# A two-layer post-norm decoder on one core: each engine orders the steps of the second half by a table of its own

## The chip, the cores and the metric

The kernel runs on one core of a Trainium2 chip. The metric is the device time of one execution in microseconds (us), as the median of several runs. The engines are named as in the profile: PE (TensorE; PEld its weight loads), DVE (VectorE), ACT (ScalarE), POOL (GpSimd) and SP (SyncE, which here only issues DMAs). They run side by side and wait for each other through semaphores, and each works off its own list of instructions strictly in order.

## What is computed

The input is 32 sequences of 128 tokens with 128 features, with a context of 77 tokens each. Two decoder layers follow each other, with a LayerNorm after every sublayer:

```python
x = _layernorm(x + _L0_attn_ref(x, ...))        # causal attention, 16 heads, ALiBi bias
x = _layernorm(x + _L0_xattn_ref(x, ctx, ctx))  # attention over the 77 context tokens
x = _layernorm(x + _L0_ffn_ref(x, ...))         # 8 experts, the best 2 weighted by the gate
x = _layernorm(x + _L1_attn_ref(x, ...))        # linear attention, elu(q)+1 and elu(k)+1
x = _layernorm(x + _L1_xattn_ref(ctx, ctx, x))  # 5 sampled places of the context per head
x = _layernorm(x + _L1_ffn_ref(x, ...))         # relu squared, then 5 steps of a spiking unit
```

Everything is float32 outside the sampled attention, whose tables are split into three bf16 parts.

## The kernel before

The sequences are worked through in 8 groups of 4. `first(g, step)` issues what an engine does for a step of layer 0 (the "x" half) of group g, `second(g, step)` the same for layer 1 (the "y" half). `run` (L218) calls them in software pipelining: x of group 0 alone, then seven combined passes, each with x of group n beside y of group n-1, then y of group 7 alone. Both halves share every engine, but have PSUM banks of their own: 0 to 3 for x, 4 to 7 for y.

The steps of x in a pass are: `load`, `xT0`, `prep1`; 22 steps `("a1", i)` of the first attention (16 chunks of 4 heads; chunk i gets its scores S on PE in step i, its bias and row maximum on DVE in step i+1, the subtraction of the maximum on POOL, the exponential on ACT in i+2, its transposes PT in i+4 and its products PV in i+5; the division by the softmax sums stands on DVE at i = 9, 13, 17, 20, the LayerNorm at i = 21); `kv2`, `xT1`, `prep2`; 22 steps `("a2", i)` of the second attention, built alike but with the subtraction on DVE; `xT2`, `gates`; and 18 steps `("m", i)` of the experts, of which the even ones make the hidden layer of an expert (PE, Gelu on ACT) and the odd ones from 3 on its output (16 matmuls on PE, then L1078 on DVE). All but the last of these outputs use PSUM bank 3, so PE writes the next one only after DVE has read the one before.

The steps of y are: `xT3`, `kv4`, `elu`, `kvsum`, `kvmask`, `nd`, `ratio`, `y4`, `norm4`, `norm4b` (linear attention; `norm4` ends in the LayerNorm's moments, POOL computes the inverse deviation, and DVE scales in `norm4b`); `xT4`, `q5`, `off`, `scale5`, four steps `place` (L1110 on: DVE arithmetic on the sample positions), `uT`, and the heads. Step `("head", h)` compares the broadcast positions of head h with the key index on DVE (L1268, the "hit" matrix), multiplies on PE the hits of head h-1 with the tables (60 small bf16 matmuls, `gather`), weights that result on DVE in two halves (L1175) and adds pairs on POOL (L894). After each 4 heads come `score` (DVE, L1184 to L1188) and `mix` (an Exp on ACT, L773, then DVE, L1193 to L1200). Then `c5T`, `y5`, `norm5`, `norm5b`, `xT5`, `h6`, `square`, `y6`, five steps `spikes`, and `out`. Four steps `tab` make the sample tables for the group whose x half is under way.

The order of the work is one list, `ORDER`, which `schedule` (L139) makes: the x steps in their order, and behind each of them the y steps that a dictionary `after` names for it. Every engine walks through this same list and issues what it has in each step.

Of the kernel before, what the change touches and what calls it, by code (L numbers as in the profile page):

```python
# [14 lines left out]
P = 128  # L15
# [5 lines left out]
B = 4  # L21
# [62 lines left out]
LAST = NATT - 1  # L84
# [51 lines left out]
def schedule():  # L136

    after = {  # L140
# [6 lines left out]
        ("a2", 7): [("head", 5)], ("a2", 8): [("head", 6), ("mix", 0)], ("a2", 9): [("head", 7)],  # L147
        ("a2", 11): [("head", 8)], ("a2", 12): [("head", 9), ("score", 1)], ("a2", 13): [("head", 10)],
        ("a2", 14): [("mix", 1)], ("a2", 15): [("head", 11)], ("a2", 16): [("head", 12)],
        ("a2", 18): [("head", 13), ("score", 2)], ("a2", 19): [("mix", 2)], ("a2", 20): [("head", 14)],  # L150
        ("a2", LAST): [("head", 15)],
        "xT2": [("head", 16)], ("m", 0): [("score", 3)], ("m", 1): [("mix", 3)], ("m", 3): ["c5T"],
        ("m", 4): ["y5", "norm5"], ("m", 5): ["norm5b"], ("m", 6): ["xT5"], ("m", 7): ["h6"],
        ("m", 8): ["square", "y6", ("spikes", 0), ("spikes", 1)], ("m", 9): [("spikes", 2)],
        ("m", 10): [("spikes", 3)], ("m", 12): [("spikes", 4)], ("m", 13): ["out"],
    }
    beside = {
        "gates": ["gate_exp", "gate_shares"], ("m", 1): [("tab", 0)], ("m", 6): [("tab", 1)], ("m", 7): [("tab", 2)],
        ("m", 11): [("tab", 3)],
    }  # L160
    steps = ["load", "xT0", "prep1"] + [("a1", i) for i in range(NATT)]
    steps += ["kv2", "xT1", "prep2"] + [("a2", i) for i in range(NATT)]
    steps += ["xT2", "gates"] + [("m", i) for i in range(2 * NE + 2)] + ["end"]
    order = []
# [5 lines left out]
ORDER = schedule()  # L170


def decoder(nc, a, out):
    NB = a["x"].shape[0]
    G = NB // B
    with ExitStack() as ctx:  # L176
# [94 lines left out]
        masked = sb("masked", [P, NB])  # L271
# [35 lines left out]
        mv = sb("mv", [P, B, 2])  # L307
        pause = sb("pause", [P, 1])
        vare = sb("vare", [P, B])
        rs = sb("rs", [P, B])  # L310
# [27 lines left out]

        e4, t4, k4 = area(0, [2, T]), area(2 * T, [2, T]), area(4 * T, [B, D])
# [60 lines left out]
        def _(sp):  # L400
# [52 lines left out]
            run(sp, first, second)  # L453
# [3 lines left out]
        def _(pe):  # L457
# [224 lines left out]
            run(pe, first, second)  # L682

        @block.scalar
        def _(act):
# [97 lines left out]
            run(act, first, second)  # L783

        @block.gpsimd
        def _(pool):
# [42 lines left out]
            def inverse_deviation(g, var, done, n):  # L829
# [15 lines left out]
            def first(g, step):  # L845
# [15 lines left out]
                elif step[0] in ("a1", "a2"):  # L861
# [13 lines left out]
                    if i == LAST:  # L875
                        inverse_deviation(g, var_ready, rs_ready, s)
                elif step == "end":
                    inverse_deviation(g, var_ready, rs_ready, 3)

            def second(g, step):  # L880
                if step in ("norm4b", "norm5b", "out"):
                    inverse_deviation(g, var2_ready, rs2_ready, {"norm4b": 1, "norm5b": 2, "out": 3}[step])
# [482 lines left out]
```

## Time and profile before

| | us |
|---|---|
| median of 3 runs (1968.28 to 1971.03) | 1969.22 |
| time of the profiled execution | 1952.85 |
| its span | 1951.0 |
| PE busy | 1589.1 (81%) |
| DVE busy | 1406.8 (72%) |
| ACT, POOL busy | 668.6, 641.3 |
| combined passes | 7, of about 229 each |

The profile comes from one execution, from the first instruction to the last. Its busy times are averages over stages that differ, so the trace of one combined pass, from 883 to 1112 us, is what to read: first the waits of PE and DVE in each stage, then the order in which the instructions stand there. A wait that is printed as [2.11 <-ACT pv L715] is idle time of the engine right before the row, and behind the arrow stands what ended it.

### The profile page before, as it was taken

The page shows a single profiled execution, that of the slowest core. Times are in us where ns is not written, and L with a number is a line of the kernel's source. Part 1 is how long each engine was busy: PE and PEld are TensorE (multiplying, and loading weights), DVE is VectorE, ACT ScalarE, POOL GpSimd, SP SyncE. Part 2 cuts the span into 40 slices and gives each one's busy share as a digit, 9 for nine tenths or more (in the row PEclk, how much of TensorE's full clock was granted, in tenths as well). Part 3 has the DMA queues.
Part 4 walks back from the last instruction along what each step waited for, and adds up shares of the span by engine and source line. Part 5 has one row for each costly group of instructions (what it writes and reads, how often), then busy time and mean ns, then how long its engine had stood idle before and what let it go on. Part 6 is the DMA issues. An engine that isn't in the chain of part 4 may idle for free. (4 is left out here: it accounts for less than half of the span.)

```text
span 1951.0 us, 38505 instructions
## 1 busy us (share of the span) xinstructions
PE 1589.1 (81%) x15488; PEld 1231.8 (63%) x15488; DVE 1406.8 (72%) x3223; ACT 668.6 (34%) x1367; POOL 641.3 (33%) x914
## 2 busy tenths in 40 slices
PE   6779877997879979798798987899787987879353
PEld 4656667666666657676585666766576765767242
DVE  4534878678786778767786687867878677876585
ACT  4433422434233433334333343243423343333100
POOL 7301633034420544106431164304442063410031
PEclk9889978999789978899898998899878997989756
DMA  6000021000310012000220002100031001200040
GB/s 201 1 1 1 1 79 61 1 15 1 96 44 1 15 34 88 18 1 15 61 78 1 15 1 88 52 1 15 15 90 35 1 15 36 86 18 7 0 138 6
DMA packets 27558, 69.94 MB, mean 36 GB/s; under 512 B 3160, under 2 KB 14456, under 8 KB 27000
## 3 DMA queue, kind: packets, MB, share of 16 engines
q1 hardware_dynamic: 27384, 67.49, 11.3%
q8 instruction: 125, 2.05, 0.4%
q14 instruction: 49, 0.40, 0.1%
HBM read 64.73 MB, written 2.75 MB: 35 GB/s over the span
## 5 line engine op out<-in xcount | busy, mean ns | idle before, releaser
L459 PE MATMUL ps<-KM,qT 128*128 128x308 f32 (+1 forms) x512 | 244.0, 569 | 64.3 <-DVE Pq L977 37.2
L459 PE MATMUL ps<-pt,VM 96*128 96x128 f32 (+1 forms) x2048 | 290.5, 290 | 4.1 <-issue 4.1
L459 PEld LDWEIGHTS ps<-pt,VM 96*128 96x128 f32 (+1 forms) x2048 | 268.2, 205 | 7.6 <-issue 5.5
L894 POOL TENSOR_TENSOR scratch<-scratch 128x160 f32<-128x160 f32 x256 | 144.5, 578 | 383.0 <-DVE scratch L1175 382.2
L831 POOL TENSOR_TENSOR vare<-mv,power 128x4 f32<-128x4 f32 x48 | 9.7, 202 | 775.8 <-DVE mv L948 775.8
L459 PE MATMUL ps<-xT,w_fc 128*128 128x512 f32 x512 | 241.9, 611 | 25.2 <-ACT hT L750 25.2
L459 PEld LDWEIGHTS ps<-w_proj,hT 128*128 128x128 f32 x2048 | 235.9, 192 | 16.3 <-issue 16.3
L699 ACT ACTIVATE Pq<-Pq 128x512 f32<-128x512 f32 (+1 forms) x256 | 140.1, 547 | 304.3 <-POOL Pq L868 159.5
L459 PEld LDWEIGHTS ps<-tab,hit 80*128 80x128 bf16 x7680 | 215.0, 98 | 39.8 <-DVE hit L1268 22.5
L459 PE MATMUL ps<-tab,hit 80*128 80x32 bf16 x7680 | 216.6, 180 | 27.6 <-DVE hit L1268 20.3
L459 PE MATMUL ps<-w_proj,hT 128*128 128x128 f32 x2048 | 237.8, 275 | 0.0
L841 POOL TENSOR_TENSOR KM<-kT,early 128x512 f32<-128x512 f32 (+1 forms) x256 | 227.3, 897 | 16.8 <-PE ps L459 10.6
L750 ACT ACTIVATE hT<-ps 128x512 f32<-128x512 f32 x256 | 151.3, 597 | 233.2 <-PE ps L459 233.0
L503 PEld LDWEIGHTS ps<-early,Pq 128*77 128x77 f32 (+1 forms) x1024 | 128.6, 150 | 138.7 <-ACT Pq L699 70.7
L688 ACT COPY pt<-ps 128x512 f32<-128x512 f32 (+1 forms) x256 | 148.4, 580 | 187.2 <-PE ps L503 185.5
L503 PE MATMUL ps<-early,Pq 128*77 128x128 f32 (+1 forms) x1024 | 165.2, 286 | 53.9 <-ACT pt L688 39.3
L868 POOL TENSOR_TENSOR Pq<-Pq,mx 128x512 f32<-128x512 f32 x128 | 139.4, 1089 | 116.9 <-DVE mx L973 116.8
L459 PEld LDWEIGHTS ps<-xT,w_fc 128*128 128x128 f32 x512 | 86.9, 194 | 141.4 <-ACT hT L750 100.9
L459 PEld LDWEIGHTS ps<-KM,qT 128*128 128x128 f32 x512 | 86.7, 206 | 107.2 <-issue 65.3
L1175 DVE TENSOR_TENSOR scratch<-ps,w 128x320 f32<-128x320 f32 x256 | 117.1, 482 | 44.9 <-PE ps L459 44.6
L1078 DVE SCALAR_TENSOR_TENSOR xb<-ps,gw,xb 128x128 f32<-128x128 f32 x224 | 63.0, 344 | 95.0 <-PE ps L459 94.8
L1268 DVE TENSOR_SCALAR hit<-hit,keys 80x2560 bf16<-80x2560 bf16 x128 | 121.5, 949 | 9.0 <-DMA hit<-u_rows 8.9
(158 smaller groups left out, 2156.4 us busy)
## 6 DMA issues: line engine op xcount, KB each, us to landing
hit<-u_rows SPq DMA_DIRECT2D x128, 400.0 KB, 3.5
xin<-in_x_dram SPq DMA_DIRECT2D x8, 256.0 KB, 3.0
w_fc<-in_L_ffn_fc_w_dram SPq DMA_DIRECT2D x1, 2048.0 KB, 17.6
out_dram<-xs SPq DMA_DIRECT2D x16, 128.0 KB, 1.8
late<-in_late_dram SPq DMA_DIRECT2D x1, 1453.0 KB, 11.1
ctxin<-in_ctx_dram SPq DMA_DIRECT2D x8, 154.0 KB
hT<-in_mask_BxS_if_dram SPq DMA_DIRECT2D x1, 1232.0 KB, 13.0
bias<-in_c_bias_dram SPq DMA_DIRECT2D x1, 1024.0 KB, 8.0
```

Source lines behind the costliest of these rows:

```text
L459: return pe.matmul(o, lhsT, rhs, start=start, stop=stop)
L503: m = pe.transpose(ap(("PT", s, k))[0:nk, n * P:(n + 1) * P], Pq[:, k % 4, n, 0:nk], ident[:, :])
L688: act.copy(dst, ap(name) if src is None else src).then_inc(em(name), 1)
L699: act.activation(Pq[:, k % 4, :, 0:nk], Pq[:, k % 4, :, 0:nk], ACT.Exp).then_inc(probs.sem, 1)
L750: act.activation(hT[:, e % 2, c, :], ap(name), ACT.Gelu).then_inc(em(name), 1)
L831: pool.tensor_tensor(vare[:, :], mv[:, :, 1], power[:, 1, :], ALU.add).then_inc(done.sem, 1)
L841: pool.tensor_tensor(KM[:, i % 4, :, 0:nk], spread_rows(kT[:, b * nk:(b + 1) * nk], HC), headmask[:, c * HC:(c + 1) * HC].unsqueeze(2).bro ...
L868: pool.tensor_tensor(Pq[:, k % 4, :, :], Pq[:, k % 4, :, :], mx[:, k % 4, :].unsqueeze(2).broadcast_to([P, HC, P]), ALU.subtract)\
L894: pool.tensor_tensor(kvs[:, h % HH, 2 * p:2 * p + 2, :, :].rearrange("q b n e -> q (b n) e"), gwt[:, k % 4, :, :, 0, :].rearrange("q b n e ...
L1078: m = dve.scalar_tensor_tensor(out=ys[:, b, :], in0=ap(name)[:, b * P:(b + 1) * P], scalar=gw[:, b, e:e + 1], in1=(ys if e else xs)[:, b, ...
L1175: dve.tensor_tensor(gwt[:, k % 4, :, :, :, :].rearrange("q t n s e -> q t (n s) e"), src, bc(w, 2 * E), ALU.mult).then_inc(em(name), 1)
L1268: dve.tensor_scalar(rows, rows, keyrow[0:NR, 0:1], None, ALU.is_equal)\
```

## The change

Each engine gets an order of its own. `schedule` still makes the list of x steps; `order_of(engine)` puts the y steps (and the `tab` steps) behind them by that engine's table in `BEHIND`. On every engine the x steps keep their order and the y steps theirs, apart from `score` and `mix` steps among the heads on DVE and the `tab` steps among the y steps. The LayerNorm scratch (`mv`, `vare`, `rs`), which both halves shared, exists once for each half, and `masked` moves into `scratch` to make room. SP issues the same DMAs in the same order.

```diff
-    after = {
-        ("a1", 1): ["xT3"], ("a1", 2): ["kv4"], ("a1", 3): ["elu"], ("a1", 4): ["kvsum"],
...
+def order_of(engine):
+
+    steps, beside = schedule()
+    after = BEHIND[engine]
     order = []
     for x in steps:
-        order += [("x", x)] + [("x", b) for b in beside.get(x, [])] + [("y", y) for y in after.get(x, [])]
+        for own in [x] + beside.get(x, []):
+            order.append(("x", own))
+            order += [("x" if step[0] == "tab" else "y", step) for step in after.get(own, [])]
     return order
...
+    "dve": {
+        ("a1", 1): ["xT3"], ("a1", 2): ["elu"], ("a1", 3): ["kvmask"], ("a1", 5): [("ratio", 0)], ("a1", 8): [
+           ("ratio", 1)], ("a1", 10): ["norm4"], ("a1", 11): ["norm4b"], ("a1", 14): ["scale5", ("place", 0)],
...
-        def run(eng, first, second):
+        def run(eng, name, first, second):
+
+            order = order_of(name)
 
             def both(gx, gy):
-                for half, step in ORDER:
+                for half, step in order:
...
-        mv = sb("mv", [P, B, 2])
+        mv_of = {half: sb(f"mv_{half}", [P, B, 2]) for half in "xy"}
...
-            run(dve, first, second)
+            run(dve, "dve", first, second)
```

Place A is DVE in the last quarter of the first attention. A pair `TENSOR_TENSOR Pq<-ps,bias` and `TENSOR_REDUCE mx<-Pq` is one chunk (the two pairs here are chunks 14 and 15), the rows on `scratch` between are `("place", 1)`. Before:

```order
L970 TENSOR_TENSOR Pq<-ps,bias 128x512
L973 TENSOR_REDUCE mx<-Pq 128x4
L1115 TENSOR_TENSOR scratch<-scratch 128x320 x2
L1115 TENSOR_TENSOR scratch<-scratch,glen 128x320
L1115 TENSOR_TENSOR scratch<-scratch 128x320
L1115 TENSOR_TENSOR scratch<-scratch,glen 128x320
L1143 SCALAR_TENSOR_TENSOR scratch<-scratch,glen 128x320
L1115 TENSOR_TENSOR scratch<-scratch 128x320
L970 TENSOR_TENSOR Pq<-ps,bias 128x512
L973 TENSOR_REDUCE mx<-Pq 128x4
```

Now:

```order
L1007 TENSOR_TENSOR Pq<-ps,bias 128x512
L1010 TENSOR_REDUCE mx<-Pq 128x4
L1007 TENSOR_TENSOR Pq<-ps,bias 128x512
L1010 TENSOR_REDUCE mx<-Pq 128x4
L1032 TENSOR_TENSOR xb<-yo,xb 128x128
L1152 TENSOR_TENSOR scratch<-scratch 128x320 x2
L1152 TENSOR_TENSOR scratch<-scratch,glen 128x320
L1152 TENSOR_TENSOR scratch<-scratch 128x320
L1152 TENSOR_TENSOR scratch<-scratch,glen 128x320
L1180 SCALAR_TENSOR_TENSOR scratch<-scratch,glen 128x320
L1152 TENSOR_TENSOR scratch<-scratch 128x320
```

Chunk 15 stood behind the eight instructions of `("place", 1)` and now stands ahead of them. All four parts of `place` still stand ahead of the LayerNorm that ends the attention.

Place B is PE from the LayerNorm of the first attention (transposes of `xs`) into the second one. `KM,qT` is the score product of a chunk, 60 matmuls `tab,hit` are the gather of one head, `early,Pq` the transposes of a chunk. Before:

```order
L464 MATMUL ps<-early,xs 128x128 x4
L459 MATMUL ps<-xT,late 128x512
L459 MATMUL ps<-KM,qT 128x308 x2
L459 MATMUL ps<-tab,hit 128x32 x60
L459 MATMUL ps<-KM,qT 128x308
L459 MATMUL ps<-tab,hit 128x32 x60
L459 MATMUL ps<-KM,qT 128x308
L459 MATMUL ps<-tab,hit 128x32 x60
L459 MATMUL ps<-KM,qT 128x308
```

Now:

```order
L499 MATMUL ps<-early,xs 128x128 x4
L494 MATMUL ps<-xT,late 128x512
L494 MATMUL ps<-tab,hit 128x32 x120
L494 MATMUL ps<-KM,qT 128x308
L494 MATMUL ps<-tab,hit 128x32 x60
L494 MATMUL ps<-KM,qT 128x308 x2
L494 MATMUL ps<-tab,hit 128x32 x60
L494 MATMUL ps<-KM,qT 128x308 x2
L538 MATMUL ps<-early,Pq 77x128 x4
```

Two gathers now stand ahead of the first chunk's scores, and the third and fourth come earlier among the chunks as well.

Place C is DVE around the LayerNorm that ends the second attention. Before, ahead of it (the rows from `scratch<-scratch,q` to `o<-scratch` are `("score", 2)` and `("mix", 2)`, the last two the fourth division):

```order
L1175 TENSOR_TENSOR scratch<-ps,w 128x320 x2
L1184 TENSOR_TENSOR scratch<-scratch,q 128x640
L1186 TENSOR_REDUCE scratch<-scratch 128x80
L1187 TENSOR_REDUCE scratch<-scratch 128x16
L1188 TENSOR_TENSOR scratch<-scratch 128x80
L1193 TENSOR_REDUCE scratch<-scratch 128x16
L1194 RECIPROCAL scratch<-scratch 128x16
L1195 SCALAR_TENSOR_TENSOR scratch<-scratch 128x80
L1197 TENSOR_TENSOR scratch<-scratch 128x640
L1200 TENSOR_REDUCE o<-scratch 128x32 x4
L984 RECIPROCAL rden<-pv 128x128
L985 TENSOR_TENSOR oT<-pv,rden 128x128
```

Now, from the end of the same fourth division to behind the LayerNorm:

```order
L1022 TENSOR_TENSOR oT<-pv,rden 128x128
L1032 TENSOR_TENSOR xb<-yo,xb 128x128
L1305 TENSOR_SCALAR hit<-hit,keys 80x2560
L1212 TENSOR_TENSOR scratch<-ps,w 128x320 x2
L1036 TENSOR_TENSOR xb<-ps,xb 128x128
L980 BN_STATS stats<-xb 128x6 x4
L982 MEMSET pause 128x1
L984 BN_AGGR mv_x<-stats 128x2 x4
L992 TENSOR_SCALAR xs<-xb,mv_x,rs_x 128x128 x4
L1305 TENSOR_SCALAR hit<-hit,keys 80x2560
L1212 TENSOR_TENSOR scratch<-ps,w 128x320 x2
L1305 TENSOR_SCALAR hit<-hit,keys 80x2560
```

`("score", 2)` and `("mix", 2)` are gone from here: they stand behind `("m", 1)` and `("m", 3)`. Two more heads (13 and 14) follow the LayerNorm, where before only head 15 and the last weighting did.

## Rows read from the trace of the kernel before

**Rows 1.** The profile's page: PE's granted clock in 40 slices of the span.

```profile
PEclk9889978999789978899898998899878997989756
```

**Rows 2.** Busy time by stretch of one combined pass, with its columns.

```profile
core 0: us, PE busy (x) PEld busy (x) DVE busy (x) ACT busy (x) POOL busy (x), PEclk, DMA share, GB/s
...
935.00:959.00 24.00, 13.07 (x79) 10.96 (x77) 19.20 (x46) 7.43 (x19) 5.55 (x9) 0.79 0.16 47
...
964.00:1034.00 70.00, 58.42 (x1132) 53.14 (x1131) 62.54 (x136) 21.74 (x54) 26.83 (x46) 0.91 0.23 73
...
1050.00:1112.00 62.00, 61.97 (x377) 45.90 (x376) 37.02 (x100) 18.68 (x32) 2.43 (x4) 1.00 0.04 12
883.00:1112.00 229.00, 195.22 (x1939) 151.75 (x1937) 176.28 (x404) 83.72 (x171) 78.99 (x112) 0.93 0.11 33
```

**Rows 3.** DVE's waits from 889 to 1034 us: total, times, longest.

```profile
DVE xs L955 <- POOL rs L833: 5.2, 3, 2.4
DVE mx L976 <- PE ps L459: 4.4, 1, 4.4
DVE scratch L1175 <- PE ps L459: 3.9, 7, 1.4
DVE rden L984 <- ACT pv L715: 2.1, 1, 2.1
DVE Pq L970 <- PE ps L459: 1.1, 1, 1.1
```

**Rows 4.** Timeline of DVE at the pass's start: start, duration, instructions, [idle before].

```profile
886.77 2.58 DVE L955 TENSOR_SCALAR xs<-xb,mv,rs 128x128 f32<-128x128 f32 x4 [1.40 <-POOL rs L833]
```

**Rows 5.** Timeline of PE at the same place, the first two chunks' scores.

```profile
888.12 1.95 PE L459 MATMUL ps<-KM,qT 128*128 128x512 f32 x4 [0.82 <-ACT cT L688]
```

**Rows 6.** Timeline of DVE at the end of the first attention.

```profile
935.82 1.72 DVE L1115 TENSOR_TENSOR scratch<-scratch 128x320 f32<-128x320 f32 x2
...
940.21 0.69 DVE L970 TENSOR_TENSOR Pq<-ps,bias 128x512 f32<-128x512 f32 x1
...
952.07 0.95 DVE L984 RECIPROCAL rden<-pv 128x128 f32<-128x128 f32 x1 [2.11 <-ACT pv L715]
...
958.82 0.95 DVE L1268 TENSOR_SCALAR hit<-hit,keys 80x2560 bf16<-80x2560 bf16 x1
```

**Rows 7.** Groups of DVE instructions by line, 964 to 1034 us.

```profile
L1268 DVE TENSOR_SCALAR hit<-hit,keys 80x2560 bf16<-80x2560 bf16 x15 | 14.3, 954 | 0.0
L1175 DVE TENSOR_TENSOR scratch<-ps,w 128x320 f32<-128x320 f32 x28 | 12.8, 482 | 4.0 <-PE ps L459 3.9
```

**Rows 8.** Timeline of DVE late in the second attention: score, mix, division.

```profile
1020.93 0.81 DVE L1184 TENSOR_TENSOR scratch<-scratch,q 128x640 f32<-128x640 f32 x1
...
1023.48 0.24 DVE L1193 TENSOR_REDUCE scratch<-scratch 128x16 f32<-128x80 f32 x1 [0.34 <-ACT scratch L773]
...
1026.67 0.95 DVE L984 RECIPROCAL rden<-pv 128x128 f32<-128x128 f32 x1
```

**Rows 9.** Timeline of PE from the second attention's LayerNorm into the experts.

```profile
1033.85 1.12 PE L464 MATMUL ps<-early,xs 128*128 128x128 f32 x4 [3.06 <-DVE xs L955]
1034.75 1.81 PE L459 MATMUL ps<-tab,hit 80*128 80x32 bf16 x60
...
1042.26 1.98 PE L459 MATMUL ps<-xT,w_fc 128*128 128x512 f32 x4 [1.66 <-ACT hT L750]
...
1048.42 1.98 PE L459 MATMUL ps<-xT,w_fc 128*128 128x512 f32 x4 [1.60 <-ACT hT L750]
1050.24 3.73 PE L459 MATMUL ps<-w_proj,hT 128*128 128x128 f32 x32
```

**Rows 10.** Timeline of ACT among the first experts.

```profile
1044.90 1.28 ACT L773 ACT_TABLE_LOAD   x1
1046.19 0.27 ACT L773 ACTIVATE scratch<-scratch 128x80 f32<-128x80 f32 x1
1046.48 1.28 ACT L750 ACT_TABLE_LOAD   x1
```

More of the change, by code:

```diff
@@ L136, in schedule @@
 def schedule():
-    after = {
[6 rows of a table removed]
[L147 to L156, printed above, removed]
     beside = {
-        "gates": ["gate_exp", "gate_shares"], ("m", 1): [("tab", 0)], ("m", 6): [("tab", 1)], ("m", 7): [("tab", 2)],
-        ("m", 11): [("tab", 3)],
+        "gates": ["gate_exp", "gate_shares"],
     }
@@ L173, in decoder @@
+ORDER = order_of("pe")
 def decoder(nc, a, out):
@@ L306, in decoder @@
         stats = sb("stats", [P, B, 6])
-        mv = sb("mv", [P, B, 2])
+        mv_of = {half: sb(f"mv_{half}", [P, B, 2]) for half in "xy"}
         pause = sb("pause", [P, 1])
-        vare = sb("vare", [P, B])
-        rs = sb("rs", [P, B])
+        vare_of = {half: sb(f"vare_{half}", [P, B]) for half in "xy"}
+        rs_of = {half: sb(f"rs_{half}", [P, B]) for half in "xy"}
         power = sb("power", [P, 2, B])
@@ L451, in second @@
                         sp.dma_start(group(out, g, P, b, B // 2), xs2[:, b:b + B // 2, :]).then_inc(stored.sem, 16)
-            run(sp, first, second)
+            run(sp, "sp", first, second)
             sp.wait_ge(stored.sem, stored.at((0, G - 1), 32))
@@ L681, in _ @@
             pe.wait_ge(w_loaded, 16 * NLOAD[0])
-            run(pe, first, second)
+            run(pe, "pe", first, second)
         @block.scalar
@@ L782, in _ @@
             act.wait_ge(prepared, 3)
-            run(act, first, second)
+            run(act, "act", first, second)
         @block.gpsimd
@@ L827, in values, with inverse_deviation @@
                 m.then_inc(vm_ready.sem, 1)
-            def inverse_deviation(g, var, done, n):
+            def inverse_deviation(g, half, var, done, n):
+                mv, vare, rs = mv_of[half], vare_of[half], rs_of[half]
                 pool.wait_ge(var.sem, var.at(g, n))
@@ L875, in first @@
                     if i == LAST:
-                        inverse_deviation(g, var_ready, rs_ready, s)
+                        inverse_deviation(g, "x", var_ready, rs_ready, s)
                 elif step == "end":
-                    inverse_deviation(g, var_ready, rs_ready, 3)
+                    inverse_deviation(g, "x", var_ready, rs_ready, 3)
             def second(g, step):
                 if step in ("norm4b", "norm5b", "out"):
-                    inverse_deviation(g, var2_ready, rs2_ready, {"norm4b": 1, "norm5b": 2, "out": 3}[step])
+                    inverse_deviation(g, "y", var2_ready, rs2_ready, {"norm4b": 1, "norm5b": 2, "out": 3}[step])
                 elif step == "xT3":
@@ L897, in second @@
                                            ALU.add).then_inc(kvs_ready.sem, 1)
-            run(pool, first, second)
+            run(pool, "pool", first, second)
         @block.vector
@@ L947, in moments @@
                 for b in range(B):
[L948 removed]
+                    m = dve.bn_aggr(mv_of[half_now[0]][:, b, :], stats[:, b, :])
                 m.then_inc(done.sem, 1)
@@ L953, in normalize @@
                 dve.wait_ge(scaled.sem, scaled.at(g, 2 * n))
+                mv, rs = mv_of[half_now[0]], rs_of[half_now[0]]
                 for b in range(B):
```

44 lines of the change are left out of this document (41 added, 3 removed), and 5 rows, old and new, of the table after.

## The prediction

> **What bounds the kernel now.** Read the profile from coarse to fine. PE's clock row never settles at 9 or full over the span [rows 1], and the pattern repeats with the combined passes, of which there are seven; so one pass explains the kernel. The chain of waits on the page covers only the end of the last group and is no help. Next the stretches of one pass [rows 2]: of 229 us PE is busy 195.2 and DVE 176.3, while ACT and POOL stay near 80. Neither of the two is the bound throughout. In the experts' stretch PE is busy 61.97 of 62 us at its full clock and DVE only 37.0: there PE is the bound and DVE has 25 us to spare. In the second attention DVE is busy 62.5 of 70 us and PE 58.4 at a granted clock of 0.91. DVE's waits show which of them leads [rows 3]: one wait of 4.4 us, right before that stretch, is for the first chunk's scores; inside it seven waits for a gather sum to 3.9, and the rest of its 7.5 us idle are small gaps. DVE hardly stops, so the second attention ends when DVE has worked off its list. The end of the first attention is the same thing sharper: DVE busy 19.2 of 24 us, PE 13.1, and that at a clock of 0.79, between its two levels of 1.2 and 2.4 GHz. So time can be had where DVE's work leaves the attentions for the experts' stretch, and where DVE's waits in the attentions go.
>
> **The sum, for one combined pass.** Times are those of the pass from 883 to 1112 us.
>
> 1. *Start of the pass.* PE's transposes for y's first step move ahead of chunk 0's scores, and they wait for DVE's normalization, which ends at 886.77 + 2.58 = 889.35 [rows 4]. The scores began at 888.12 [rows 5]; they now begin at about 889.35 + 0.6 = 889.95 (four transposes at the full clock, half of the 1.12 us they take at the low one [rows 9]), and DVE's first chunk with them, 1.8 us later. About 1.1 us of this DVE waited for a later chunk anyway [rows 3]. **+0.7**, bounds 0 and +1.8.
>
> 2. *First LayerNorm of y.* DVE's longest wait for POOL's deviation is 2.4 us [rows 3]. It had two chunks and a division between moments and scaling, but POOL did its chunk work first. Now POOL stands ready when the moments come, and DVE has one chunk (2 x 0.69 us [rows 6]) to do meanwhile, against the 1.40 us that it waits for POOL where nothing lies between [rows 4]. **-2.2**, bounds -2.4 and 0.
>
> 3. *Place A.* `("place", 1)` runs from 935.82 to 940.21, 4.4 us, ahead of chunk 15 [rows 6]. With chunk 15 ahead of it, POOL, ACT and PE work that chunk off beside DVE's arithmetic. DVE's own work before the LayerNorm stays the same, so only its wait at the fourth division goes, 2.11 us [rows 6]; PE's idle time moves rather than shrinks. **-2.1**, bounds -2.1 and 0. By here the LayerNorm of the first attention ends 3.6 us earlier.
>
> 4. *Place B.* DVE's 4.4 us wait for the first scores [rows 3] is filled with two more comparisons (0.95 us each) and the weightings (0.48 x 2 a head) [rows 7]. But two gathers of about 1.65 us (the row of 60 matmuls in [rows 9]) now stand ahead of these scores. Comparisons 1 and 2 and weightings 0 and 1 make 3.8 us of work done early, and the first scores come 3.3 us later: **0**, bounds -3.8 and +3.3. The hits need rows that a DMA brings; SP's order is untouched, and its chain starts from the end of the `place` work, with some 2 us less until DVE wants them, since the wait of term 3 lay between.
>
> 5. *Place C.* Out of DVE's list ahead of the second LayerNorm go `("score", 2)` and `("mix", 2)`, 1026.67 - 1020.93 = 5.74 us less a wait of 0.34 [rows 8], so 5.4; and two heads, each 0.95 + 2 x 0.48 = 1.9 us by instruction, some 1.8 packed, so 3.7. **-9.1**, bounds -9.1 and 0 (0 if PE turns out to set the pace).
>
> 6. *Waits for gathers in the second attention.* 3.9 us now [rows 3]; PE's gathers come from two to five chunks later from head 7 on, with their hits made earlier, so I take half as gone: **-2.0**, bounds -3.9 and +2.
>
> 7. *PE near its own bound there.* Of PE's 58.4 us [rows 2] two gathers leave the stretch (3.3). What remains is 55, and from the start of the last division, 1026.67 [rows 8], to the transposes at 1033.85 [rows 9] are 7.2 us, in which PE has one gather: 5.5 us idle at least. 60.5 against 70, so no more than 9.5 us can be had in this stretch, whatever DVE saves. Terms 5 and 6 ask for 11.1. With both engines so close they will wait for each other now and then; by the places in the two lists and the rows' durations PE waits about 1 us for the hits of head 8 and 1.5 us for those of head 11. **+4.5**, bounds +1.6 and +11.
>
> 8. *Opening of the experts.* PE waits 1.66 and 1.60 us for ACT there [rows 9]. Two heads' gathers (3.3 us) are added, and one of them with `("tab", 0)` stands where PE would wait while DVE and ACT prepare the gate. **0**, bounds -1 and +3.3.
>
> 9. *ACT's tables.* `("mix", 2)` takes its Exp among the Gelus now, as only `("mix", 3)` did: one more pair of table loads, 1.28 us each with 0.27 of Exp between [rows 10]. Behind `("m", 2)` a block of 16 matmuls, 3.7 us [rows 9], covers it. `("mix", 3)` waits for DVE's `("mix", 2)` and `("score", 3)`, 5.4 us by [rows 8], behind expert 0; ACT is then free for the Gelus of `("m", 6)` some 1.4 us after PE wants them. **+1.4**, bounds 0 and +4.
>
> 10. *Rest of the experts.* DVE takes up 9.1 us there, out of the 25 free. The tight place is bank 3: PE produces an expert's output every 7.4 us or less (twice the 3.73 of [rows 9], hidden layer and output) and needs the one before read. `mix`, `score`, `mix` between experts 0 and 1 leave less than 1 us of slack, the spikes between 4 and 5 about the same. **+0.7**, bounds 0 and +4. POOL's adds have no other work beside them; its residual for the sampled attention only moves behind the chunks. The separate LayerNorm scratch takes no wait away.
>
> Sum: 0.7 - 2.2 - 2.1 + 0 - 9.1 - 2.0 + 4.5 + 0 + 1.4 + 0.7 = **-8.1 us a pass**, and over seven passes **-57 us**. The first and last passes have one half only: there the order hardly differs, 0 with bounds -2 and +2. The profiled execution took 1952.85 us, so it would take 1896; the median of the runs shown lies 16.4 us above that execution, so I forecast 1969.2 - 57 = **1912 us**.
>
> **What the Trainium skill says against it.** In the trace, PE's granted clock is 0.79 where PE is busy 13 of 24 us and 1.00 where it never stops [rows 2]. The page "TensorE: Matmul & The Clock Gate", in the section on psum-queue depth-cycling, says that a PE that idles briefly between groups of matmuls can swing between its two clock levels without any long gap. By that rule the second attention, where short mutual waits replace long ones, could lose more than it gains; it is rival D below. Another rule: right behind the Exp of `("mix", 3)` the next table load starts 0.02 us later [rows 10], with no further cost. "ScalarE: Activation LUTs", section "What ACT_TABLE_LOAD costs", counts a drain of about 1.38 us with each load. By the page term 9 would be 2.8 us larger and the total 1932; the sum stays with the row.
>
> **The rivals.**
>
> A, my forecast, chance 0.55: 1880 to 1932 by its terms.
>
> B: PE sets the pace of the second attention. Chunks 5 to 12 keep only one gather among them, the late chunks get five, and the in-order PE holds the chunks behind a gather whose hits DVE has not made. Then term 7 is +9 and the total is -3.6 a pass: 1944 us. For it: PE's 58.4 of 70 us. Against: DVE's waits for PE behind the first chunk are only 3.9 us. Chance 0.2.
>
> C: the two engines fit together, term 7 at its bound of +1.6 and terms 9 and 10 at 0: -13.1 a pass, 1877 us. For it: each engine's order can now follow its own waits. Chance 0.12.
>
> D, slower: PE's clock. Of PE's 58.4 us there, 15 gathers of 1.65 us (25 us) are 32-column matmuls that hardly depend on it; the other 34 us would nearly double. At 0.91 some 18% of the stretch runs at 1.2 GHz; were it all, about 28 us would be added, of which PE's 11.6 us of idle time absorbs a part: +13 to +16 in place of the gains of terms 5 to 7. With terms 1 to 4 (-3.6) and 8 to 10 (+2.1) that is about +13 a pass, 2060 us. It turns the sign once the stretch's clock falls under about 0.75. Chance 0.05.
>
> E: nothing comes of it. DVE's work is the same in sum, and if what leaves the attention comes back one for one as PE waiting for DVE at bank 3 (terms 8 to 10 at their upper ends, 11 us), that is +9 on the sum's 2.1, and the pass stays near 229: 1962 to 1977, either side. Chance 0.08 in all. That the tables do not take effect is excluded: the instruction lists differ as places A to C show.
>
> **The numbers.** A measurement of this kernel can tell about 0.2%, 4 us, from no change. Faster by more than that: A, B, C and a little of E, 0.88. Within: 0.05. Slower: D and the rest of E, 0.07. The range from 1878 to 1950 takes in A, most of B and C, and leaves out D, E and the outer ends, together under 0.2.
>
> **What the changed profile would show.** If I am right: passes of some 221 us; DVE's wait for POOL in the first attention near nothing and its wait at the fourth division gone; PE's longest wait at the end of the first attention no longer for the transposes but for the division; DVE's busy time higher among the experts by about 9 us with PE still near 100% there; the stretch between the two LayerNorms of the attentions shorter by 6 to 8 us, not by 9 or more; one gap of 1 to 2 us for ACT at `("m", 6)`. Wrong would be: a clock row with more 7s and 8s (D), PE's waits for L1268's hits above 4 us a pass (B), L1078 running late with PE waiting for it (E), or a first attention as long as before, which would refute terms 2 and 3.

## The result and the profile after

The changed kernel takes 1824.26 us (median of 4 executions, 1822.03 to 1827.62), the kernel before 1970.12 (1968.28 to 1971.7). The ratio is 0.9261 with a 95% interval of 0.9244 to 0.9279: 146 us less, where I had forecast 57. The sign was right, the size was not, and 1824 lies under the lower end of my range.

The page of the changed kernel, busy times and granted clock in 40 slices:

```profile
PE 1565.7 (86%) x15488; PEld 1213.0 (67%) x15488; DVE 1419.8 (78%) x3223; ACT 684.2 (38%) x1381; POOL 641.7 (35%) x914
PEclk9889979999789988999799998999888998999656
```

The clock row looks like that of before [rows 1]; the mean is 0.900 in this execution and was 0.898. Of the 131 us between the two profiled spans (1951.0 and 1820.2), 107 are PE idle for less: 254.5 us instead of 361.9. The other 23 are PE busy for less with the same 15488 matmuls, mostly in the second attentions of the slower passes of before (shown below). Now the stretches of the fourth combined pass, in the first fence of the changed kernel (first attention, second attention, opening of the experts, experts, whole pass; the borders are PE's transposes after each LayerNorm and its first output product), in the second of the kernel before (columns as in [rows 2]):

```profile
821.16:892.43 71.27, 58.41 (x337) 43.87 (x335) 63.26 (x133) 33.29 (x71) 44.41 (x54) 0.92 0.05 13
892.43:956.40 63.97, 57.60 (x1019) 50.48 (x1019) 56.23 (x119) 22.30 (x55) 27.97 (x47) 0.87 0.31 93
956.40:972.83 16.43, 16.43 (x213) 11.19 (x214) 14.13 (x39) 6.28 (x10) 4.67 (x8) 0.79 0.01 2
972.83:1034.22 61.39, 61.36 (x373) 45.55 (x372) 43.52 (x114) 24.06 (x37) 2.43 (x4) 1.00 0.04 12
821.16:1034.22 213.06, 193.81 (x1938) 151.08 (x1937) 177.13 (x402) 85.93 (x173) 79.49 (x112) 0.92 0.12 36
```

```profile
882.71:958.99 76.28, 58.74 (x336) 43.51 (x335) 63.64 (x133) 33.40 (x71) 44.34 (x54) 0.93 0.05 15
958.99:1033.85 74.86, 61.91 (x1139) 54.61 (x1139) 63.17 (x137) 22.93 (x56) 30.16 (x51) 0.90 0.25 76
1033.85:1050.24 16.39, 13.13 (x92) 8.03 (x93) 12.74 (x38) 8.90 (x13) 2.06 (x4) 0.84 0.00 1
1050.24:1111.35 61.11, 61.11 (x373) 45.52 (x372) 36.38 (x97) 18.50 (x31) 2.43 (x4) 1.00 0.04 12
```

What to see: the attentions give 5.0 and 10.9 us, the opening nothing, the experts cost 0.3. In the second attention PE has 120 matmuls fewer, the two gathers of [rows 9] that left; they fill the opening, where PE is now busy all the time. DVE's busy time there falls by 6.9 us and its idle time by 4.0. The 7.1 us of DVE work that arrive among the experts disappear in its slack.

PE's waits in the second attention, before (959 to 1033.85 us) and after (892.4 to 956.4); what was waited for, total, times, longest:

```profile
PE ps L459 <- DVE Pq L977: 4.8, 4, 1.8
PE ps L464 <- DVE xs L955: 3.1, 1, 3.1
PE ps L459 <- DVE oT L985: 2.8, 1, 2.8
```

```profile
PE ps L499 <- DVE xs L992: 3.6, 1, 3.6
...
PE ps L494 <- DVE hit L1305: 0.7, 2, 0.5
...
PE ps L494 <- DVE oT L1022: 0.3, 1, 0.3
```

The wait for the LayerNorm (`xs`) stays; those for DVE inside the attention, 7.6 us and another 0.5 for hits, become 1.0. On DVE's side of the same stretch the wait for the first chunk's scores falls from 4.4 us [rows 3] to 0.7, with a wait of 0.7 for a DMA and one of 0.7 for ACT that were not there. Its waits for gathers fall from 3.9 us [rows 3] to

```profile
DVE scratch L1212 <- PE ps L494: 2.1, 3, 1.5
```

Over all passes (us; the border times read from the timeline of PE in each profile):

| mean of the combined passes | first attention | second attention | opening | experts | pass |
|---|---|---|---|---|---|
| before | 76.3 or 78.6 | 74.8 to 79.0 | 16.4 | 61.1 | 231.1 |
| the change | 71.3 or 73.2 | 64.0 | 15.1 or 16.4 | 61.4 | 212.5 |

The seven passes give 131 us in the profiled executions (spans 1951.0 and 1820.2), and the first group and the tail nothing. The rest of the 146 is a difference between executions: the profiled one of before was 16.4 us under its median, that of the change 2.2. In the other executions of the kernel before, recorded beside the experiments, the time is 1961 to 1972 us at a mean granted clock of 0.886 to 0.893; the profiled one had 1952.85 us at 0.898.

### The profile page after: what moved, and what is told of

It reads as the page before. It is cut to its first block and busy times, and to the rows that moved or that the text cites. A ratio compares the mean times of both kernels' runs of the same rounds, so it can differ in the third digit from the quotient of the medians.

```text
span 1820.2 us, 38533 instructions
## 1 busy us (share of the span) xinstructions
PE 1565.7 (86%) x15488; PEld 1213.0 (67%) x15488; DVE 1419.8 (78%) x3223; ACT 684.2 (38%) x1381; POOL 641.7 (35%) x914
## 5 line engine op out<-in xcount | busy, mean ns | idle before, releaser
L494 PE MATMUL ps<-pt,VM 96*128 96x128 f32 (+1 forms) x2048 | 278.2, 282 | 4.1 <-issue 4.1
L494 PEld LDWEIGHTS ps<-pt,VM 96*128 96x128 f32 (+1 forms) x2048 | 256.0, 197 | 8.0 <-issue 6.9
L494 PE MATMUL ps<-KM,qT 128*128 128x308 f32 (+1 forms) x512 | 238.3, 560 | 4.6 <-POOL KM L877 2.1
L930 POOL TENSOR_TENSOR scratch<-scratch 128x160 f32<-128x160 f32 x256 | 148.3, 602 | 213.6 <-DVE scratch L1212 212.0
L538 PEld LDWEIGHTS ps<-early,Pq 128*77 128x77 f32 (+1 forms) x1024 | 123.9, 145 | 103.6 <-issue 60.0
L538 PE MATMUL ps<-early,Pq 128*77 128x128 f32 (+1 forms) x1024 | 158.5, 278 | 23.3 <-ACT pt L723 12.2
L867 POOL TENSOR_TENSOR vare_y<-mv_y,power 128x4 f32<-128x4 f32 x24 | 4.9, 203 | 446.6 <-DVE mv_y L984 446.6
L1305 DVE TENSOR_SCALAR hit<-hit,keys 80x2560 bf16<-80x2560 bf16 x128 | 136.0, 1065 | 11.2 <-DMA hit<-u_rows 10.6
L723 ACT COPY xT<-ps 128x512 f32<-128x512 f32 x48 | 28.1, 586 | 225.5 <-PE ps L499 225.3
## 6 DMA issues: line engine op xcount, KB each, us to landing
hT<-in_mask_BxS_if_dram SPq DMA_DIRECT2D x1, 1232.0 KB, 12.8
```

Source lines behind the costliest of these rows:

```text
L494: return pe.matmul(o, lhsT, rhs, start=start, stop=stop)
L538: m = pe.transpose(ap(("PT", s, k))[0:nk, n * P:(n + 1) * P], Pq[:, k % 4, n, 0:nk], ident[:, :])
L723: act.copy(dst, ap(name) if src is None else src).then_inc(em(name), 1)
L867: pool.tensor_tensor(vare[:, :], mv[:, :, 1], power[:, 1, :], ALU.add).then_inc(done.sem, 1)
L930: pool.tensor_tensor(kvs[:, h % HH, 2 * p:2 * p + 2, :, :].rearrange("q b n e -> q (b n) e"), gwt[:, k % 4, :, :, 0, :].rearrange("q b n e ...
L1305: dve.tensor_scalar(rows, rows, keyrow[0:NR, 0:1], None, ALU.is_equal)\
```

## The experiments

Times are medians; "of the change" means against 1824.3. Diffs are of the tables in the changed kernel. "Common places" are those of one list for all engines, as the kernel before had one; I took DVE's new places for it. PE's step `("head", h)` works off the hits of head h-1, so "the gather of head 14" means the one in step `("head", 14)`.

**e1, one common list.** Splits the change into better places and places of each engine's own.

```diff
-BEHIND = {"sp": {...}, "pe": {...}, "act": {...}, "pool": {...}, "dve": {...}}
+BEHIND = {each engine: the places of "dve", with the steps that this engine has}
```

> One list again for all engines, but with DVE's new places; steps that DVE has no part in stand at PE's new places. If the gain comes from where DVE's work stands, this keeps most of it: 1824 to 1850 us. If it comes from each engine having a list of its own (PE's gathers and POOL's adds standing elsewhere than DVE's weightings), most of it is lost: 1890 us or more, with PE and POOL waiting for DVE inside the second attention.

Measured: 1890.3 us, ratio 0.9601 (0.9576 to 0.9625). 80 us come from the places, 66 from the engines having their own; the time lies at the edge of the second expectation, but less than half of the gain is lost. Its second attention takes 70.4 to 73.9 us, its experts 63.7. In the pass that I read PE waits 4.4 us for hits there, where the kernel before has 0.5 and the change 0.7. In the second attention of that pass (926.87 to 998.03 us) the largest waits of DVE and of PE are for each other:

```profile
DVE scratch L1278 <- PE ps L560: 7.2, 9, 3.4
```

```profile
PE ps L560 <- DVE hit L1371: 4.4, 2, 3.9
PE ps L560 <- DVE Pq L1080: 2.5, 4, 0.9
```

**e2 and e3, one half of the pass at a time.** e2 has the steps of the first attention at the new places and all others at the old, e3 the reverse.

```diff
 # e3: first attention as before, e.g.
-"dve": ("a1", 8): [("ratio", 1)], ("a1", 10): ["norm4"], ("a1", 16): [("place", 1)]
+"dve": ("a1", 6): [("ratio", 1)], ("a1", 8): ["norm4"], ("a1", 15): [("place", 1)]
```

> The new tables for the steps behind the first attention's, the old list for everything later. By the landmarks of the two traces the stretch up to the second attention's transposes got 5.2 us shorter a pass in the mean: about -36 us, 1934 us. My sum had 3.6 us a pass there: 1945 us. If the first stretch only gains because the later ones feed it earlier, there is nothing: 1965 us or more.

> The reverse: the old list behind the first attention's steps, the new tables from there on. If the two parts simply add, about -95 us: 1875 us. If the second attention's gain needs the first one's (an earlier or better packed start), less than that: 1900 us or more.

Measured: e2 1916.1 us, 0.9737 (0.9709 to 0.9766); e3 1861.1, 0.9456 (0.9436 to 0.9476). Both lie under all that I had expected. The first attention gives 54 us and the rest 109; together 163 where the whole gives 146. The profiled executions give 32 and 92 us, together 124 where the whole gives 131. So the excess of the medians is not a gain of the halves: it has the size of the 16 us by which the profiled execution of before lies under its median, and each half seems to save them alone. That was not tested further. My terms 1 to 3 had 25 for the first, terms 4 to 10 had 32 for the rest: both halves were priced too low, and the second failed by more. In e2 the second attention alternates from pass to pass between 75.6 and 78.85 us, with the same instructions in the same order. The separate LayerNorm scratch is in every run of this study and was not tested alone. But e2's opening and experts take 16.4 and 61.1 us as before, and e3's first attention, 77.7 to 78.3 us, is no shorter than the 76.3 or 78.6 of before, so no gain of its own is seen.

**e4, score 2 and mix 2 back in the second attention** (my fifth term).

```diff
-"dve": ("m", 1): [("score", 2)], ("m", 3): [("mix", 2), ("score", 3)]
+"dve": ("a2", 20): [("head", 12), ("score", 2), ("mix", 2)], ("m", 3): [("score", 3)]
-"act": ("m", 2): [("mix", 2)]
+"act": ("a2", 20): [("mix", 2)]
-"pool": ("m", 3): [("head", 12)]
+"pool": ("a2", 17): [..., ("head", 12)]
```

> Of the change, only the third score and the third mix go back into the second attention, ahead of its LayerNorm on DVE and ACT (and POOL's add that they need). If DVE's list sets that stretch's end, each pass gets 5.4 us longer: +38 us, 1862 us. If PE was the bound there, as my seventh term had it, part of it hides: +10 to +20 us, 1834 to 1844.

Measured: 1863.2 us, 0.9468 (0.9447 to 0.9488), 39 more than the change; the second attention grows by 6.2 us to 70.2. These two steps, with POOL's adds of head 12, carry 39 of the 146 us, as the first expectation had it. DVE's list does set the stretch's end: PE now stands longer before its transposes.

```profile
PE ps L550 <- DVE xs L1043: 9.6, 1, 9.6
```

**e5, PE at the common places,** the other engines as in the change.

```diff
-"pe": "kv2": [("head", 0)], "prep2": [("head", 1), ("head", 2)], ... "xT2": [("head", 14)], "gate_exp": [("tab", 0), ("head", 15)]
+"pe": ("a2", 0): [("head", 0), ("head", 1), ("head", 2)], ... ("a2", 21): [("head", 13), ("head", 14)], "gates": [("head", 15)]
```

> The changed kernel with PE's table alone at the places of the common list of the first experiment (each of PE's steps where DVE has its part). If the 66 us between the common list and the change are PE standing at a gather whose hits DVE has not made, most of them come back: 1870 to 1890 us. If they are POOL's or ACT's, little: under 1840 us.

Measured: 1888.3 us, 0.9593 (0.9570 to 0.9616): 64 us more than the change, within what the first expectation gave. PE's own places carry nearly all that own lists are worth. PE's timeline at the end of the second attention, of e5, and below it of the change (start, duration, instructions, idle before):

```profile
992.90 1.79 PE L546 MATMUL ps<-tab,hit 80*128 80x32 bf16 x60 [4.37 <-DVE hit L1357]
994.53 1.09 PE L551 MATMUL ps<-early,xs 128*128 128x128 f32 x4
```

```profile
956.40 1.11 PE L499 MATMUL ps<-early,xs 128*128 128x128 f32 x4 [3.61 <-DVE xs L992]
957.31 1.81 PE L494 MATMUL ps<-tab,hit 80*128 80x32 bf16 x60
```

In e5 the gather of head 14 stands ahead of the transposes, though DVE makes its hits only behind the normalization that the transposes wait for. PE stands 4.37 us and then works off the gather and the transposes in the wrong order.

**e13, head 14 alone put right in e5.**

```diff
-"pe": ("a2", 21): [("head", 13), ("head", 14)]
+"pe": ("a2", 21): [("head", 13)], "xT2": [("head", 14)]
```

> e5 (TensorE at the common places, 1888.3) with one step moved: TensorE's gather of head 14 from behind the last chunk to behind the transposes of the second LayerNorm, where the change has it. In e5 TensorE waited 4.4 us there for hits that VectorE makes only behind its LayerNorm normalization, with the transposes queued behind. Theory (this one place is a mutual wait and carries the largest part of e5's 64 us): 4 to 4.5 us a pass come back, 1852 to 1858. Rival (the loss is the sum of many small waits in the second attention, and this one only shifts): at most 12 us back, 1876 or more.

Measured: 1872.5 us, 0.9519 (0.9493 to 0.9545), 16 of the 64 us. Neither expectation holds: the second attention falls from 71.6 to 69.1 us on average. The visible wait of 4.4 is mostly exchanged for one of 2.6 for the normalization itself; the longest wait was worth 2.4.

**e14, all of PE's gathers (its steps head 0 to 16) at the change's places, xT3 and the table steps at the common ones.**

```diff
 # against e5
-"pe": ("a2", 0): [("head", 0), ("head", 1), ("head", 2)], ("a2", 1): [("head", 3)], ... "gates": [("head", 15)], ("m", 2): [("head", 16), ("tab", 0)]
+"pe": "kv2": [("head", 0)], "prep2": [("head", 1), ("head", 2)], ... "gate_exp": [("head", 15)], ("m", 0): [("head", 16)], ("m", 2): [("tab", 0)]
```

> e5 with all of TensorE's gathers (heads 0 to 16) at the change's places; xT3 and the four table steps stay at the common ones. In e5 the experts were 2.3 us a pass longer (18 us of the 64) and the second attention 7.5. Theory (the gathers' places carry the second attention, the table steps the experts): 1840 to 1846. Rival (the experts' 2.3 us also come from a gather, head 16 standing behind chunk 2 of the experts): within 4 of the change, 1824.

Measured: 1834.8 us, 0.9331 (0.9314 to 0.9349). Neither expectation holds. The gathers bring back 53.5 of the 64 us, and the second attention is 62.9 to 64.0 again. The experts stay at 63.7: with the gathers moved, their 2.3 us are left to the table steps (xT3 stands in the first attention). In e5 and here PE waits there 0.9 us for DVE's `xs` and 0.7 for ACT's `xT`, where the change has `("tab", 2)` in between.

**e9, PE's own table alone on e1's common list.**

```diff
-each engine: the places of "dve"
+"pe": as in the change; every other engine: the places of "dve"
```

> The common list of e1 for VectorE, ScalarE, GpSimd and SyncE, with the change's own table for TensorE alone. e1 took 1890.3, and giving TensorE the common places inside the change lost 64 us. Theory (own places are worth something on TensorE only): 1812 to 1830, about the change or the 12 us better that e6 had with GpSimd at the common places. Rival (TensorE can use its own places only if ScalarE, GpSimd or SyncE move too): at least half of the 66 us stays lost, 1855 to 1890.

Measured: 1836.7 us, 0.9327 (0.9301 to 0.9353). 54 of the 66 us come with PE's table, close to the theory and 7 us over its bound.

**e6 and e15, POOL.** e6 has POOL at the common places, e15 only its adds of the heads.

```diff
-"pool": ("a1", 10): ["norm4b"], ("a2", 2): [heads 1, 2, 3], ("a2", 5): [head 4], ("a2", 14): [heads 5, 6], ("a2", 17): [heads 7 to 11]
+"pool": ("a1", 11): ["norm4b"], ("a2", 0): [heads 1, 2], ("a2", 1): [head 3], ... one head behind each head of "dve"
```

> The changed kernel with POOL's table alone at those common places. If POOL's adds among the chunks hold up the masked keys that PE waits for, this loses 20 us or more: 1845 us and up. If PE's places are what counts, it stays within 10 us of 1824.

> The change with GpSimd's adds of heads 1 to 16 at the common places, and its norm4b, xT4, norm5b and out at the change's. e6 with all of them common was 12.0 us better, with VectorE busy for 34 us less (its norm of the second half 392 ns instead of 501, its hits 963 instead of 1065). Theory (the adds bunched at places 14 and 17 run beside VectorE's hits and slow them; worth 0.8 us a pass in the second attention and 3.2 in the last half pass): 1812 to 1817. Rival (the gain comes from norm4b, of which this run keeps the change's place): within 3 of the change, 1822 to 1826.

Measured: e6 1812.3 us, 0.9213 (0.9194 to 0.9233); e15 1814.0, 0.9224 (0.9209 to 0.9239). I had expected e6 to be slower or about equal; it is 12 us faster than the change. e15, with the heads alone, keeps 10 of these 12. Groups of DVE instructions by line, the change and then e6:

```profile
L1305 DVE TENSOR_SCALAR hit<-hit,keys 80x2560 bf16<-80x2560 bf16 x128 | 136.0, 1065 | 11.2 <-DMA hit<-u_rows 10.6
L992 DVE TENSOR_SCALAR xs<-xb,mv_y,rs_y 128x128 f32<-128x128 f32 x96 | 42.2, 501 | 15.2 <-POOL rs_y L869 14.1
```

```profile
L1366 DVE TENSOR_SCALAR hit<-hit,keys 80x2560 bf16<-80x2560 bf16 x128 | 123.2, 963 | 11.6 <-DMA hit<-u_rows 10.8
L1053 DVE TENSOR_SCALAR xs<-xb,mv_y,rs_y 128x128 f32<-128x128 f32 x96 | 31.7, 392 | 31.1 <-POOL rs_y L930 30.9
```

The comparisons (`hit`) take 12.8 us longer in the change. In e15, where only the adds stand elsewhere, they take 119.5 us and wait 17.4, so the places of the adds decide it, but a part comes back as waiting. Not all of it is adds running beside them: the longest comparison of the pass that I read runs beside POOL's residual and key products, and in e15 its counterpart waits 2.06 us for the DMA and takes 0.88.

```profile
893.34 1.08 POOL L849 TENSOR_TENSOR xb<-xs,rows 128x512 f32<-128x512 f32 x1
893.87 2.56 DVE L1305 TENSOR_SCALAR hit<-hit,keys 80x2560 bf16<-80x2560 bf16 x1 [0.66 <-DMA hit<-u_rows]
894.39 1.35 POOL L877 TENSOR_TENSOR KM<-kT,early 128x308 f32<-128x308 f32 x2
```

The normalization takes 10.5 us longer in the change than in e6 and waits 16 less, which is the second term of my sum (below).

**e7, place 1 ahead of chunk 15 again** (my third term).

```diff
-"dve": ("a1", 16): [("place", 1)]
+"dve": ("a1", 15): [("place", 1)]
```

> The changed kernel with the second part of DVE's place work ahead of the last chunk of the first attention again. By my third term 2.1 us a pass come back, +15 us: 1839 us. If DVE's list is the only bound there and the wait at the fourth division does not return: 1824 us.

Measured: 1836.1 us, 0.9333 (0.9313 to 0.9354), 12 more than the change: 1.7 us a pass against my 2.1. DVE's wait of 2.1 us for ACT at the fourth division is back in it, and the change has none.

**e8, xT3's transposes behind chunk 1's place again** (my first term).

```diff
-"pe": "prep1": ["xT3"], ("a1", 1): ["kv4"]
+"pe": ("a1", 1): ["xT3", "kv4"]
 # the same on "act"
```

> The changed kernel with the transposes for y's first step behind the second chunk's scores again, on PE and ACT. By my first term their early place costs 0.7 us a pass, so -5 us: 1819 us. If the linear attention's chain gains more from the early start than the first chunk loses, it gets slower: 1830 us or more.

Measured: 1814.3 us, 0.9219 (0.9199 to 0.9239), 10 less than the change: 1.4 us a pass, twice my 0.7 and within its bounds.

**e10, gathers 1 and 2 behind chunk 0's scores** (my fourth term).

```diff
-"pe": "prep2": [("head", 1), ("head", 2)], ("a2", 0): [("head", 3)]
+"pe": ("a2", 0): [("head", 1), ("head", 2), ("head", 3)]
```

> The change with TensorE's heads 1 and 2 (their gather matmuls) back behind the scores of chunk 0 of the second attention; all else as in the change. My fourth term: the place costs and gives nothing, as VectorE has the chunk's scores or the hits to wait for either way: 1824 within 4. Rival: the two gathers (0.6 to 0.9 us each) stand on TensorE ahead of the chunk's scores and hold VectorE up there, so taking them away gains about 1.5 us a pass, 1814. Second rival: in the change they fill a wait of TensorE, and behind the scores they hold up chunk 1: 1.5 us a pass lost, 1835.

Measured: 1824.3 us, 0.9268 (0.9246 to 0.9290), the same as the change. PE's place for these two gathers costs nothing and gives nothing; both rivals fall. DVE's comparisons ahead of chunk 0, the other half of my fourth term, were not moved back.

**e11, e6 and e8 together.**

> e6 and e8 together: GpSimd at the common places, and the transposes of xT3 behind chunk 1 of the first attention on TensorE and ScalarE. If the two gains are apart they add: 1824.3 less 12.0 and 10.0, 1802. Rival: both work at the same wait of the first attention and only one is to be had: 1812.

Measured: 1811.8 us, 0.9202 (0.9181 to 0.9223). The rival holds: the two gains are not additive. With POOL's places alone nearly every pass takes 211.6 us, with the transposes alone half of them do, and with both all. e11 and e6 are the fastest kernels of this study; e8 and e15 lie within 3 us of them.

**e12, two more steps of DVE behind the LayerNorm.**

```diff
 # against e11
-"dve": ("a2", 18): [("mix", 1), ("head", 11)], ("a2", 20): [("head", 12)], ("a2", 21): [("head", 13), ("head", 14)]
+"dve": ("a2", 18): [("head", 11)], ("a2", 21): [("head", 12), ("mix", 1), ("head", 13), ("head", 14)]
-"pe": ("a2", 21): [("head", 13)], "xT2": [("head", 14)]
+"pe": "xT2": [("head", 13), ("head", 14)]
-"pool": ("a2", 20): [("head", 12)]
+"pool": ("a2", 21): [("head", 12), ("head", 13), ("head", 14)]
```

> e11 with VectorE's head 12 and mix 1 moved behind the second LayerNorm's statistics (with head 12 on GpSimd, and head 13's gather on TensorE behind the last chunk). Theory that VectorE's list still sets the end of the second attention: the two steps are about as long as half of what e4 moved (6.2 us a pass for a score, a mix and their neighbours), so 2 to 3 us a pass gained, 1785 on top of e11 at 1802. Rival: TensorE, with 57.6 of the stretch's 64 us busy, has become the bound, and what leaves VectorE comes back as a wait of TensorE for the hits of heads 12 to 14: within 5 of e11 or slower.

Measured: 1836.5 us, 0.9328 (0.9306 to 0.9349), 25 more than e11. The rival holds. The second attention does end 1.7 us earlier (61.5), but the opening takes 21.2 us instead of 15.7. PE's timeline of e12 there:

```profile
962.04 1.11 PE L555 MATMUL ps<-early,xs 128*128 128x128 f32 x4 [4.24 <-DVE xs L1048]
962.94 1.81 PE L550 MATMUL ps<-tab,hit 80*128 80x32 bf16 x60
967.68 1.78 PE L550 MATMUL ps<-tab,hit 80*128 80x32 bf16 x60 [2.93 <-DVE hit L1361]
```

DVE's steps stand between the LayerNorm and the hits that PE wants next, ahead of the gate. In the second attention DVE now waits 5.2 us for gathers (2.2 in e11), the longest time 3.3, so PE begins to set the pace there. The limit of moving work behind the LayerNorm is DVE's load in the opening, 13.5 of 15.7 us busy in e11: the experts' slack begins only behind it.

## Why the prediction was too small

**Right.** Where time could be had, and by which mechanism: DVE's list sets the end of the second attention (e4, where PE waits 9.6 us for it), DVE's work is free among the experts (43.5 of 61.4 us busy, PE still at 61.36). The wait at the fourth division is gone (e7), the gathers ahead of chunk 0 cost nothing (e10), the opening is unchanged (16.43 against 16.39 us).

**The step that failed is term 7.** I worked out that PE's work left room for 9.5 us less in the second attention and then charged 4.5 us for mutual waits, from positions in the two lists and durations. Terms 4 to 6 asked for 11.1 us; measured in the same pass are 10.9, more than the 9.5 that I had called the most there is. One reason is in the trace: I had PE idle for 5.5 us from the start of the last division on, and it is 4.4, since it does two gathers beside that division. The mutual waits are the 0.7 us for hits and 0.3 for `oT` above. What I had taken for a risk of own lists is what they remove: on one common list PE waits 7.9 us for DVE's hits, `Pq` and `oT` and DVE 7.2 us for gathers (e1), and e5 puts PE back to the common places, and waits of PE of 4.4, 1.0 and three for `Pq` appear, with 7.6 us more in this stretch. I had counted DVE's waits for gathers (3.9 us) but not PE's mirror of them inside the stretch, 4.8 us for `Pq` and 2.8 for `oT`, which stood in the trace. Of the 64 us that PE's table is worth, e13 and e14 give 16 to head 14's gather, 38 to the others, and 10 to the table steps and xT3 together.

**The pass that I read was a fast one.** "One pass explains the kernel" was the second thing that failed. Five of seven passes of before are 3 to 4 us longer. Windows of two second attentions of the kernel before, whose instructions are the same:

```profile
495.00:573.40 78.40, 64.73 (x1138) 57.13 (x1138) 63.13 (x137) 22.84 (x56) 30.16 (x51) 0.86 0.24 72
959.00:1033.85 74.85, 61.90 (x1139) 54.60 (x1139) 63.16 (x137) 22.93 (x56) 30.15 (x51) 0.90 0.25 76
```

The timeline of PE in the slower one, after a short wait and some microseconds on:

```profile
510.17 1.37 PE L459 MATMUL ps<-KM,qT 128*128 128x308 f32 x2 [1.64 <-DVE Pq L977]
511.33 1.06 PE L503 MATMUL ps<-early,Pq 128*77 128x128 f32 x4
512.18 1.71 PE L459 MATMUL ps<-pt,VM 96*128 96x128 f32 x8
513.73 1.66 PE L459 MATMUL ps<-tab,hit 80*128 80x32 bf16 x60
515.23 0.77 PE L459 MATMUL ps<-KM,qT 128*128 128x308 f32 x2
515.83 0.60 PE L503 MATMUL ps<-early,Pq 128*77 128x128 f32 x4
```

The same two score products take 1.37 us at the lower level of the clock (granted 0.50 from 510.17 to 511.50 us) and 0.77 at the higher (1.00 from 515.23 to 516.40). In the change the second attention is 64.0 us in each of seven passes, at a granted clock of 0.85 in two of them and 0.87 in five. So the lower level still occurs there, but no longer moves the end. On this the Trainium skill, "TensorE: Matmul & The Clock Gate", section on psum-queue depth-cycling, says of another kernel that PE idles briefly and often between groups of matmuls there, and that its clock swings between the levels. The trace of before agrees in the row at 510.17, but not behind every short wait: at 529.29 us, in the same stretch, two score products behind a wait of 1.75 us take 0.76. My rival D turned the rule against the change, but the short waits for DVE went down (8.1 to 1.0 us), not up. What makes a given pass of before slow or fast was not settled: in e2 they alternate strictly.

**The sum, term by term,** in the pass that I had read:

| | forecast | measured |
|---|---|---|
| terms 1 to 3, first attention | -3.6 | -5.0 |
| terms 4 to 7, second attention | -6.6 | -10.9 |
| term 8, opening | 0 | 0 |
| terms 9 and 10, experts | +2.1 | +0.3 |
| a pass | -8.1 | -15.6 |

So 7.5 us a pass in that pass, times seven 52 us; the other passes add some 22 (18.7 a pass on average less 15.6, times seven); and 14 us are the offset between the profiled execution of before and its median, which I carried over and which the change hardly has (16.4 and 2.2 us). That is 88 us, the distance from 1912 to 1824.

Term 1: DVE's first chunk starts 8.23 us into the pass instead of 6.56, 1.7 later; the 1.1 us that a later chunk waited are gone, which leaves 0.6. e8 puts its worth at 1.4 by the medians. Term 2 was right in the wait and wrong in the gain. DVE at the first y LayerNorm before, then in the change:

```profile
920.83 1.83 DVE L955 TENSOR_SCALAR xs<-xb,mv,rs 128x128 f32<-128x128 f32 x4 [2.41 <-POOL rs L833]
```

```profile
856.72 3.32 DVE L992 TENSOR_SCALAR xs<-xb,mv_y,rs_y 128x128 f32<-128x128 f32 x4
```

The wait of 2.41 us is gone and the same four instructions take 1.5 us more. POOL multiplies beside them without a pause, three of 1.04 to 1.05 us from 856.65 us on, where before one stood there; 0.9 us are left of 2.2. In e6 wait and short normalization are back, and its first attention takes the same 71.3 us, so by the stretch's end even these 0.9 are not seen. Term 3 was 2.1 and e7 shows 1.7. The three give less than their 3.6 and the stretch gave 5.0: DVE's waits for PE at L1243 (0.8 us, now 0) and for ACT at L1102 (0.9, now 0.4) also went, which I did not price. That leaves about 1.7 us. Three groups of DVE instructions there take 1.8 us less for the same work (`xb<-yo,xb` 1.6 to 0.8 us, L1102's 2.0 to 1.3, `qT<-scratch` 1.5 to 1.3); why they do is not shown. Term 4 comes out at about 0 as forecast: DVE's first chunk starts 9.2 us behind the stretch's start instead of 5.2, 4.0 later where I had 3.3 (the two gathers took 3.38 us, at the lower level of the clock), and the work done early is longer too. Its hits did meet a wait for the DMA, 0.66 us. Term 5 was 9.1 and DVE's busy time there fell by 6.9: its comparisons take 1072 ns on average instead of 954, the one of 2.56 us above most of all. DVE's idle time made up for it with 4.0, of which I had priced 2.0 in term 6.

Terms 9 and 10 charged 2.1 us for a table load and for DVE's slack behind bank 3. ACT's timeline in the change:

```profile
973.64 1.28 ACT L808 ACT_TABLE_LOAD   x1
974.94 0.27 ACT L808 ACTIVATE scratch<-scratch 128x80 f32<-128x80 f32 x1
975.22 1.28 ACT L785 ACT_TABLE_LOAD   x1
...
980.75 1.28 ACT L808 ACT_TABLE_LOAD   x1
983.18 0.27 ACT L808 ACTIVATE scratch<-scratch 128x80 f32<-128x80 f32 x1 [1.15 <-DVE scratch L1225]
```

The load for the second Exp runs at 980.75, ahead of the wait for DVE that the Exp has; so it lies inside that wait and costs nothing of its own. PE shows no wait among the experts. Its 61.4 us there are 0.3 more than before. The section "What ACT_TABLE_LOAD costs" of "ScalarE: Activation LUTs" in the Trainium skill counts a drain of about 1.38 us with a load; here the next instruction starts 0.02 us behind it, so the measurement decides against it for this case.

**The rivals.** B (PE sets the pace, 1944), D and E fell. C had the right mechanism, the two engines fitting together, and came nearest with 1877; it was still worked out from the one pass, with terms 1 to 3 as I had sized them. My range followed the terms of a single pass of a single execution, and its lower end was too high for it. At 1878 it also shut out C's own 1877, so it did not take in most of C, as I wrote.

## What to carry to other kernels

When two in-order engines feed each other from one list, add up the waits on both sides: in the second attention PE's 7.9 us for DVE and DVE's 7.2 us for PE on one common list (e1) became 1.0 and 2.1 once each had its own order. Read the slowest and the fastest of the repeated passes before multiplying one by their number, and check how the profiled execution stands to its median. A step can leave a full stretch only if no engine wants its result, or that of a step behind it, before the slack begins: e4 and e12 are the two sides of that border.

## What was new about the hardware

DVE runs slower where POOL works beside it: four normalizations of 128x128 in f32 took 1.83 us with 2.41 of waiting, or 3.32 without, and the comparison of 80x2560 in bf16 took 963 or 1065 ns on average by where POOL's steps stood, 869 to 3427 singly in the change. The Trainium skill, "SBUF — State Buffer", section "SBUF: two separate sides", describes one pair of ports that certain DVE instructions and POOL's take as an exclusive lock, each for its whole instruction. These rows agree with it as far as they go: single normalizations took 332 to 1080 ns in the changed kernel, the longest about as long as one of POOL's own multiplications, which kept their 1.04 us. 60 gather matmuls of 32 columns take 1.65 us at a granted clock of 1.00 (at 969.74 us before) and 1.81 at 0.50 (at 964.93), while score products go from 0.77 to 1.37, so the low level costs the gathers a tenth.
